# Rows of scale and shift spread by TensorE, sign tables in the gaps of a chain, ternaries as planned steps

## The chip, the core and the metric

The kernel runs on one core of a Trainium2 chip. The metric is device time in microseconds (us), median of the runs. Five engines work side by side, each through its own queue in order: TensorE (PE), VectorE (DVE), ScalarE (ACT), GpSimd (POOL) and SyncE (SP), which here issues nearly all transfers. They wait for each other on semaphores.

## What is computed

Two layers of a conditioned network over x, reshaped to 4 batches of 512 tokens and 256 channels, float32. In the first, weights are quantised to -1, 0, 1 and activations to 8 bits; scale, shift and gate come out of a chain of five such products on the condition vector:

```python
def _bitlinear(x, w, nw, b=None):
    xn = rmsnorm(x) * nw                        # activations: round to 8 bits, per token
    wq = clip(round(w / mean|w|), -1, 1) * mean|w|
    ...
params = _bitlinear(_rmsnorm(h, wr, 1e-06), wa4, na4, ba4)
s_msa, sc_msa, g_msa, s_mlp, sc_mlp, g_mlp = jnp.split(params, 6, axis=1)
mx = _layernorm(x) * (1 + sc_msa[:, None, :]) + s_msa[:, None, :]
i, f, g = bitlinear of mx with wi, wf, wg       # then a recurrent scan, wo
x = x + g_msa[:, None, :] * attn_out
mlp_in = _layernorm(x) * (1 + sc_mlp[:, None, :]) + s_mlp[:, None, :]
x = x + g_mlp[:, None, :] * _hgrn_mlp(mlp_in, wm1, nm1, wm2, nm2)
```

The second layer is 16-head attention and an MLP with scale, shift and gate of its own (ada).

## The kernel before

**Setup.** ScalarE sums the absolute values of each chain matrix as it lands (`abs_sums`), TensorE adds them over the partitions (`totals`), VectorE makes the mean (`mean_of`) and two sign tables for each matrix (`signs`). `quantise` makes a step's 8-bit vector, with two waits in its middle: for TensorE's column sum and for a power on GpSimd (`chain_rms`). wa4, the largest (12 tiles of 128x1536), comes in four loads; ScalarE makes signed tables of its first `ACT_TILES`, VectorE pairs of tables of the others (`signs_wa4`). Then come the main weights wf, wi, wg, wo (128x512 each), wm1 (128x4096) and wm2 (128x2048): `abs_sums`, `totals`, `means_of_layer`, and the ternaries themselves, by `ternary` on VectorE (two operations each) and by `act_ternary` on ScalarE.

TensorE's stream at the end of the chain is: ada products (`modulation1`), gate rows of layer 1, totals of the main weights, product with w_proj, `products(4)` with wa4, and 24 instructions that turn the parameters into rows of 4 batches. ScalarE copies these rows out, sends them to DRAM (`mod0_dram`), and SP reads them back with each row spread over 128 partitions (`mods_in`). The semaphores `mod0_ready` and `main_tern` hold the layers back until setup and ternaries are over.

**Layers.** A planner in the kernel (`plan`) simulates five engines. Each step has an engine, a cost and steps that it waits for; a step's level is the length of the path behind it plus a number from `RANK`, by section and batch. At each moment an idle engine takes the ready step of the highest level; it never keeps idle for one that is not ready yet. Steps of VectorE that are in `SHARED_PORT` and all steps of GpSimd are planned one at a time. `woven` then writes out each engine's stream in order of the planned times, so the order within an engine is fixed. Batch i uses slot i % 2 of the arena; x lies in three rooms. Steps of the start: `stats` (statistics), `rstd0` (root, on GpSimd), `norm_a` and `norm_b` (scale and shift, VectorE), `z_f` on VectorE, `z_i`, `z_g` on GpSimd, `amax`, `scale`, `round`, then `zf`, `pf` on TensorE, the silu `pi_` on ScalarE, `d1` and the scan `td_` on VectorE.

Of the kernel before, what the change touches and what calls it, by code (L numbers as in the profile page):

```python
# [69 lines left out]
for _n, _k in (("nf", DIM), ("ni", DIM), ("ng", DIM), ("no", DIM), ("gn", DIM), ("nm1", DIM), ("nm2", HID),  # L70
# [28 lines left out]
SHARED_PORT = frozenset(("norm_a", "norm_b", "z_f", "scale_f", "scale_i", "scale_g", "dscale_f", "dscale_ig", "dscale1", "dscale2", "dscale3", "d1", "z_o", "scales1", "add1", "norm1a", "norm1b", "z_m", "scales2", "yn3", "scales3",  # L99
# [7 lines left out]
    "in": "x_in mods_in stats rstd0 norm_a norm_b ssx rms0 z_f z_i z_g amax_f amax_i amax_g scale_f scale_i scale_g round_f round_i round_g dscale_f dscale_ig "  # L107
# [10 lines left out]
    "in": [244, 69, 19, 98],  # L118
    "out": [8, -2, 493, 496],
    "mlp": [-66, 58, 59, 97],  # L120
    "down": [332, -38, 147, 128],
    "qkv": [2, -133, 16, 63],
    "A": [11, -5, 12, 11],
    "B": [13, -4, 12, 14],
    "tail": [59, -13, 31, 413],
    "tail_mlp": [6, -41, 4, 59],
# [3 lines left out]
DRAINED = frozenset(("z_f", "scale_f", "scale_i", "d1", "z_o", "scales1", "dscale1", "add1", "norm1a", "norm1b", "z_m", "scales2", "dscale2", "scales3", "dscale3", "add2"))  # L130
# [30 lines left out]
def mixer_steps(i):  # L161
# [4 lines left out]
    sp("x_in", 0.43, *([(i - ROOMS, "out")] if i >= ROOMS else []), late=4.0)  # L166
# [5 lines left out]
    vec("norm_a", 1.67, ("mods_in",), *most)  # L172
    vec("norm_b", 1.67, ("rstd0",))
    act("ssx", 1.61, ("norm_b",))
    rms, pool_i, pool_g, vec_f, vec_i, vec_g, pe_f, pe_i, pe_g, act_f, act_i, act_g = (
# [4 lines left out]
    pool_g("z_g", 2.35, ("z_i",))  # L180
# [11 lines left out]
    two(act_f, "zf_", 0.6, *all_of, each=[("zf",)])  # L192
    two(pe_f, "pf", 0.44, ("zf_", 1), **product)
# [5 lines left out]
    two(pe_i, "pi", 0.44, ("zi_", 1), **product)  # L199
# [3 lines left out]
    two(pe_g, "pg", 0.44, ("zg_", 1), **product)  # L203
# [4 lines left out]
    two(vec, "td_", 1.22, ("tf_", 1), each=[("td",)])  # L208
# [14 lines left out]
    two(pe, "pw", 0.44, ("w_", 1), **product)  # L223
# [4 lines left out]
    vec("norm1a", 1.67)  # L228
# [11 lines left out]
    for t in range(TT):  # L240
        for h in range(2):
            pe("G", 0.44, *([("m_", 1), *([(s2, "fc2_", 1)] if i >= 2 else [])] if t + h == 0 else []), n=(t, h), late=0.35)
# [135 lines left out]
def plan():  # L378
# [17 lines left out]
    now, events = 0.0, [0.0]  # L396
# [31 lines left out]
    def ready(c, engine, key):  # L428
        if ready_at[c] is None:
            at = 0.0  # L430
# [136 lines left out]
def build(nc, d):  # L567
# [143 lines left out]
    at = place["pro_raw"][0]  # L711
# [3 lines left out]
    assert at <= place["pro_raw"][1]  # L715
# [92 lines left out]
    mod0_ready = sem("mod0_ready")  # L808
    main_tern = sem("main_tern")
# [69 lines left out]
    def _(sp):  # L879
# [21 lines left out]
        sp.wait_ge(rows_stored, 16)  # L901
        sp.wait_ge(prod_ready, 5)
        sp.dma_start(w_fc1, d["w_fc1"].rearrange("(k p) n -> p k n", p=P)).then_inc(ld_l1, 16)
        sp.dma_start(w_fc2, d["w_fc2"].rearrange("(k p) n -> p k n", p=P)).then_inc(ld_l1, 16)
        sp.wait_ge(gate_row_ready, 1)
        sp.dma_start(gate1_dram, gate_row).then_inc(rows_stored, 16)
        sp.wait_ge(abs_done, acol)

        def batch_in(i):
# [89 lines left out]
    def _(pool):  # L999
# [124 lines left out]
    def _(act):  # L1124
# [55 lines left out]
        act.wait_ge(setup_done, 1)  # L1180

# [166 lines left out]
        woven(*(c(i) for i in range(BATCH) for c in (mixer, input_f, input_i, input_g, hidden_gates, hidden_squares, keep_values, tail)),  # L1348
# [4 lines left out]
    def _(pe):  # L1353
        pe.wait_ge(ppre, 5 + len(epsilons))
        pe.wait_ge(consts, 2)
# [18 lines left out]
        def colsum_and_max(s, k):  # L1374
# [3 lines left out]
            colsum(k)  # L1378
            pe.wait_ge(zdiag_ready, s + 1)
# [36 lines left out]
        colsum_and_max(2, KA)  # L1416
        products(2)
        totals(["wa4"])
# [9 lines left out]

        pe.wait_ge(par_ready, 1)
# [4 lines left out]
        totals([n for n, _, _ in MAIN])  # L1434
        pe.wait_ge(ld_proj, 16)
        pe.wait_ge(bv_ready, 1)
        for k in range(CT):
# [726 lines left out]
```

## Time and profile before

| | us |
|---|---|
| median of 3 runs | 698.63 (698.2 to 698.83) |
| profiled execution | 698.6 |
| its span, first to last instruction | 696.7 |
| TensorE / VectorE / ScalarE / GpSimd busy | 548.8 / 495.0 / 413.1 / 136.6 |
| mean granted TensorE clock | 0.929 |

Times in the rows below count from the start of the span. A row of a timeline names start, duration, engine, line, operation, and in brackets the idle time before it and what ended it. A matmul's stated end is modelled.

### The profile page before, as it was taken

What the parts mean: (1) busy time and instruction counts of PE and PEld (TensorE: products, weight loads), DVE (VectorE), ACT (ScalarE), POOL (GpSimd) and SP (SyncE); (2) the same over time, 40 slices, a digit from 0 to 9 for tenths busy, and PEclk for the clock granted to TensorE, in tenths of its full rate; (3) what the DMA queues carried; (4) which work ended last, traced back from release to release, by engine and by line L of the source; (5) the groups of instructions that cost most, each with busy time, mean ns of one, the idle gap of its engine ahead of it and who ended that gap; (6) DMA issues with size and microseconds to landing.
All of it is one profiled execution on the core that took longest, in us unless ns stands there. A gap on an engine that the chain in (4) does not pass through costs nothing.

```text
span 696.7 us, 9498 instructions
## 1 busy us (share of the span) xinstructions
PE 548.8 (79%) x3106; PEld 307.5 (44%) x3117; DVE 495.0 (71%) x935; ACT 413.1 (59%) x785; POOL 136.6 (20%) x152
## 2 busy tenths in 40 slices
PE   0137804453378889999999979899989999999996
PEld 0136603342163612356465335666534423345575
DVE  1656838687898997668879997887999586753002
ACT  4679804474537338887376886753386568874310
POOL 1111014422527002023001441420132000001100
PEclk9999965695789959999999999999989999999999
DMA  7994370000001500153000400062001530000001
GB/s 290 417 375 182 134 253 1 0 2 0 0 1 54 191 34 2 52 153 114 8 2 0 141 1 1 16 179 82 1 18 44 161 117 2 1 2 0 1 1 60
DMA packets 26328, 53.95 MB, mean 77 GB/s; under 512 B 3856, under 2 KB 20244, under 8 KB 24360
## 3 DMA queue, kind: packets, MB, share of 16 engines
q1 hardware_dynamic: 25480, 52.53, 21.9%
q10 hardware_dynamic: 800, 0.81, 0.3%
q8 instruction: 26, 0.43, 0.3%
q14 instruction: 22, 0.18, 0.1%
HBM read 44.75 MB, written 8.45 MB: 76 GB/s over the span
## 4 chain that ended last, share of the span: by engine, by line
PE 54%; DVE 18%; issue 10%; ACT 6%; DVEq 4%; POOL 3%; DMA 2%; SPq 1%; ACTq 1%; POOLq 1%
PE ps L1491 11%; PE ps L1618 8%; PE ps L1649 7%; PE ps L1601 7%; PE ps L1575 6%; PE ps L1480 5%; DVE negm L2068 4%; PE ps L1467 3%; PE ps L1536 2%; DVE arena L1869 1%; DVE arena L1861 1%; DVE amax L1876 1%; DMA xx<-in_x 1%; DVE arena L1893 1%; PE ps L1396 1%
## 5 line engine op out<-in xcount | busy, mean ns | idle before, releaser
L2068 DVE TENSOR_REDUCE negm<-ps 128x2 f32<-128x1024 f32 x128 | 150.6, 1216 | 19.8 <-PE ps L1575 19.4
L1324 ACT ACTIVATE arena<-ps 128x512 f32<-128x512 f32 x256 | 134.6, 604 | 41.4 <-PE ps L1601 39.9
L1467 PE MATMUL ps<-ident,arena 128*128 128x128 f32 x320 | 48.0, 297 | 56.8 <-DVE arena L1893 42.6
L1601 PE MATMUL ps<-arena 99*128 99x512 bf16 x256 | 80.5, 395 | 1.7 <-ACT arena L1324 1.0
L1575 PE MATMUL ps<-arena 97*128 97x512 bf16 x256 | 75.6, 396 | 6.7 <-DVE negm L2068 3.8
L1618 PE MATMUL ps<-arena 128*32 128x512 f32 x512 | 71.7, 632 | 1.8 <-ACT arena L1324 1.6
L1467 PEld LDWEIGHTS ps<-ident,arena 128*128 128x128 f32 x320 | 40.5, 154 | 68.0 <-issue 29.3
L1649 PE MATMUL ps<-w_fc,arena 128*128 128x256 f32 x256 | 58.4, 379 | 0.1
L1491 PE MATMUL ps<-arena,w_fc 128*128 128x512 f32 x128 | 57.1, 593 | 0.9 <-ACT arena L1210 0.7
L2097 DVE TENSOR_TENSOR arena<-ps,gates 128x512 f32<-128x512 f32 x16 | 11.0, 687 | 59.2 <-PE ps L1649 41.5
L1649 PEld LDWEIGHTS ps<-w_fc,arena 128*128 128x128 f32 x256 | 48.4, 190 | 8.8 <-issue 1.3
L1601 PEld LDWEIGHTS ps<-arena 99*128 99x128 bf16 x256 | 22.5, 98 | 63.7 <-issue 29.3
L1345 ACT ACTIVATE arena<-ps,cols 128x512 f32<-128x512 f32 x32 | 22.0, 687 | 38.4 <-PE ps L1491 38.4
L1194 ACT ACTIVATE arena<-ps 128x512 bf16<-128x512 f32 x40 | 22.8, 607 | 35.6 <-PE ps L1467 35.5
L1575 PEld LDWEIGHTS ps<-arena 97*128 97x128 bf16 x256 | 22.6, 99 | 45.8 <-DVE negm L2068 14.4
L1141 ACT ACTIVATE xx<-arena 128x2048 bf16<-128x2048 f32 (+4 forms) x25 | 34.4, 1376 | 11.7 <-DMA arena<-in_wa 11.7
L1094 POOL TENSOR_TENSOR arena<-arena,rows 128x1024 f32<-128x1024 f32 x12 | 28.1, 2359 | 52.4 <-DVE arena L2034 52.4
L1480 PE MATMUL ps<-tern_all,arena 128*128 128x256 bf16 x256 | 33.6, 281 | 6.0 <-ACT arena L1194 4.0
L1491 PEld LDWEIGHTS ps<-arena,w_fc 128*128 128x128 f32 x128 | 24.1, 190 | 27.5 <-issue 25.5
L1184 ACT ACTIVATE arena<-arena 128x256 bf16<-128x256 f32 x48 | 19.4, 420 | 23.2 <-DVE arena L1869 17.7
L1480 PEld LDWEIGHTS ps<-tern_all,arena 128*128 128x128 bf16 x256 | 25.0, 100 | 15.0 <-issue 7.9
L1536 PE MATMUL ps<-tern_all,arena 128*128 128x512 bf16 x123 | 30.2, 388 | 1.7 <-ACT arena L1194 1.0
(191 smaller groups left out, 955.3 us busy)
## 6 DMA issues: line engine op xcount, KB each, us to landing
arena<-in_wa SPq DMA_DIRECT2D x4, 2304.0 KB, 22.9
arena<-kparts_scratch SPq DMA_DIRECT2D x48, 128.0 KB
arena<-qparts_scratch SPq DMA_DIRECT2D x48, 128.0 KB
arena<-mod_scratch SPq DMA_DIRECT2D x8, 384.0 KB, 5.4
kparts_scratch<-arena SPq DMA_DIRECT2D x24, 128.0 KB, 2.1
qparts_scratch<-arena SPq DMA_DIRECT2D x24, 128.0 KB, 2.1
arena<-in_wm SPq DMA_DIRECT2D x1, 2048.0 KB, 10.5
xx<-in_x SPq DMA_DIRECT2D x4, 512.0 KB, 8.6
```

What stands on the lines that cost most here:

```text
L1094: nc.gpsimd.tensor_tensor(sgate[s][t], y[s][:, t], rows[:, ROWS["nm2"][0]:ROWS["nm2"][1]], ALU.mult).then_inc(yn_ready[s], 1)
L1141: nc.scalar.activation(absjunk[:, c % 2, 0:e - a], flat[:, a:e], ACT.Abs, accum_out=asum[:, c:c + 1]).then_inc(abs_done, 1)
L1324: nc.scalar.activation(PR[s][:, n % 2, j, :], bank_of(i, "B", e), ACT.Exp).then_inc(bank_taken[BANK[i, "B", e]], 1)
L1467: last = nc.tensor.transpose(bank_of(i, name, c)[:, t * P:(t + 1) * P], src[:, t, c * P:(c + 1) * P], ident[:])
L1480: last = nc.tensor.matmul(bank_of(i, name, a)[:, (t % 2) * DIM:(t % 2 + 1) * DIM], xT[:, k, t * P:(t + 1) * P], w[:, k, :], start=k == 0, ...
L1491: last = nc.tensor.matmul(bank_of(i, name, n), w[:, k, n * P:(n + 1) * P], xT[:, k, :], start=k == 0, stop=k == CT - 1)
L1536: last = nc.tensor.matmul(bank_of(i, name, t, h), xq[s][:, 0, c, t * P:(t + 1) * P], tern["wm1"][:, c, at + h * 512:at + (h + 1) * 512], s ...
L1575: last = nc.tensor.matmul(banks_of(i, "A", k)[:, n % 2], QS[s][0:A_ROWS, h, t * P:(t + 1) * P], KS[s][0:A_ROWS, h, :], start=True, stop=True)
L1601: nc.tensor.matmul(bank_of(i, "B", e), KS[s][0:B_ROWS, h, kt * P:(kt + 1) * P], QS[s][0:B_ROWS, h, :], start=True, stop=True).then_inc(ban ...
L1618: last = nc.tensor.matmul(bank_of(i, "O", g)[32 * j:32 * j + 32], V[s][:, kt, g * HPG + j, :], PR[s][:, n % 2, j, :], start=kt == 0, stop= ...
L1649: last = nc.tensor.matmul(bank_of(i, "fc2", a)[:, (t % 2) * DIM:(t % 2 + 1) * DIM], gelu[s][:, k, t * P:(t + 1) * P], w_fc2[:, k, :], star ...
L2068: nc.vector.tensor_reduce(negm[:, s * HG + g, t, j:j + 2], banks_of(i, "A", k), AX.X, ALU.max, negate=True).then_inc(bank_taken[BANK[i, "A ...
```

## The change

1. **Chain.** `ACT_TILES` goes from 5 to 6; `signs_wa4` counts single operations, which stand in the waits of `quantise`; the mean of wa4 moves into the wait of step 2 and its totals beside that step's; the small silu comes after three loads of wa4.
2. **Rows.** For batches 0 and 1, TensorE multiplies each parameter column, spread to 128 columns, with the identity, so that the first half of the rows (shift, scale, gate of the mixer) stands on all partitions in PSUM; ScalarE copies it. The second half still goes by DRAM, as do both halves of batches 2 and 3.
3. **Ternaries.** They become steps `t_wf` to `t_wm1` of the schedule, counted by `tern_in` and `tern_wide`, and each product waits for its own. The raw main weights move to the end of their room, and steps that overwrite them wait.
4. **Order.** TensorE's totals of the main weights come last in the setup; the w_proj product goes ahead of the gate rows. x of batches 1 and 2 is loaded once all sums are done; w_qkv moves from ScalarE's queue to SP's. `RELEASE` gives the planner earliest times; `RANK` is new throughout.

```diff
-SIGNS = (1,1,2,2)
-ACT_TILES = 5
+GT_LT = 2
+ACT_TILES = 6
+SPREAD_BANKS = ((5, 4), (6, 7))
+RELEASE = {(0, "x_in"): 0.0, (0, "norm_a"): 2.5, (1, "stats"): 3.0, (1, "norm_a"): 6.0, (2, "stats"): 4.0, (0, "mods_in"): 11.0, (1, "mods_in"): 11.0}
-SHARED_PORT = frozenset(("norm_a", ...
+SHARED_PORT = frozenset(("t_wf", "t_wi", "t_wg", "t_wo", "norm_a", ...
 RANK = {
-    "in": [244, 69, 19, 98],
-    "out": [8, -2, 493, 496],
-    "mlp": [-66, 58, 59, 97],
...
+    "in": [363, 40, 24, 62],
+    "out": [-23, 155, 519, 304],
+    "mlp": [-142, -17, 13, 248],
...
+    if i == 0:
+        ternary, wide_ternary = chain("DVE", i), chain("ACT", i)
+        for name in ("t_wf", "t_wi", "t_wg", "t_wo"):
+            ternary(name, 1.3)
+        wide_ternary("t_wm2", 4.1)
+        for piece in range(4):
+            wide_ternary("t_wm1", 2.1, n=(piece,))
...
-    two(pe_f, "pf", 0.44, ("zf_", 1), **product)
+    two(pe_f, "pf", 0.44, ("zf_", 1), *after_ternary(("t_wf",)), **product)
...
         # SP
+        sp.wait_ge(abs_done, acol)
+        for i in range(1, ROOMS):
+            sp.dma_start(xr[i], ...).then_inc(x_loaded[i], 16)
         sp.wait_ge(prod_ready, 5)
...
-            for half in range(2):
+            for half in range(0 if i >= 2 else 1, 2):
...
         # ACT
-        for load in range(2):
-            abs_sums("wa4", load)
-        act.wait_ge(gate_in, 1)
-        nc.scalar.activation(sgc[:], gy[:, 0:KA, :], ACT.Silu).then_inc(silu_ready, 1)
-        for load in range(2, WA4_LOADS):
+        for load in range(WA4_LOADS):
+            if load == WA4_LOADS - 1:
+                act.wait_ge(gate_in, 1)
+                nc.scalar.activation(sgc[:], gy[:, 0:KA, :], ACT.Silu).then_inc(silu_ready, 1)
             abs_sums("wa4", load)
...
-        act.wait_ge(inv_ready, 2)
-        for n in ("wm1", "wm2"):
-            act_ternary(tern[n], raw[n], n).then_inc(main_tern, 1)
+        for i in range(2):
+            act.wait_ge(mods_spread, i + 1)
+            nc.scalar.activation(view(f"mods{i}")[:, 0:2 * DIM], ps[:, SPREAD_BANKS[i][0], :], ACT.Copy).then_inc(mods_copied, 1)
+            nc.scalar.activation(view(f"mods{i}")[:, 2 * DIM:3 * DIM], ps[:, SPREAD_BANKS[i][1], 0:DIM], ACT.Copy).then_inc(mods_copied, 1)
...
         # PE, behind products(4)
+        pe.wait_ge(par_ready, 2)
+        for i in range(2):
+            for k in range(3 * CT):
+                bank, at = SPREAD_BANKS[i][k // 4], k % 4 * P
+                last = nc.tensor.matmul(ps[:, bank, at:at + P], bcast(par[:, k, i], 1, P), ident[:], start=True, stop=True)
+            last.then_inc(mods_spread, 1)
         pe.wait_ge(row_copied, 1)
+        pe.wait_ge(gate_row_ready, 1)
         for half in range(2):
             ...
-        nc.tensor.matmul(small[:, 0:1], ones[:], ones[:, 0:1], start=True, stop=True).then_inc(mod0_ready, 1)
-        pe.wait_ge(ld_l1, 48)
+        pe.wait_ge(mods_copied, 4)
+        totals([n for n, _, _ in MAIN])
         pe.wait_ge(row_copied, 3)
-        pe.wait_ge(main_tern, len(MAIN))
...
         # DVE
-        vec.wait_ge(main_tern, len(MAIN))
+        def ternaries():
+            for n in ("wf", "wi", "wg", "wo"):
+                yield 0, "t_" + n
+                if n == "wf":
+                    means_of_layer()
+                    ...                          # the two operations on dq
+                ternary(n)
...
-            vec.wait_ge(mods_loaded[s], r * 16 + 16)
-            if i >= 2:
+            if i < 2:
+                vec.wait_ge(mods_copied, 2 * i + 1)
+            else:
...
-        woven(*(c(i) for i in range(BATCH) for c in (mixer, input_f, ...
+        woven(ternaries(), *(c(i) for i in range(BATCH) for c in (mixer, input_f, ...
```

## Rows read from the trace of the kernel before

**Rows 1.** The page, TensorE's busy tenths in 40 slices of 17.4 us
```profile
PE   0137804453378889999999979899989999999996
```

**Rows 2.** Busy time by stretch: stretch, length, engines' busy us (instructions), clock, DMA
```profile
90.00:100.00 10.00, 0.00 (x0) 0.00 (x0) 0.20 (x1) 0.00 (x0) 0.10 (x1) 0.60 0.78 247
```

**Rows 3.** Chain that ended last, in order of time: start, us, what
```profile
75.04 6.18 PE ps L1396 x228
...
82.79 5.29 PE ps L1446 x24
```

**Rows 4.** Timeline of VectorE: first normalisation of batch 0
```profile
99.80 1.40 DVE L1845 BATCH_NORM_STATS2 bst<-xx 128x6 f32<-128x256 f32 x4 [11.23 <-DMA xx<-in_x]
...
101.58 1.64 DVE L1861 SCALAR_TENSOR_TENSOR arena<-xx,mv,arena 128x256 f32<-128x256 f32 x4
103.25 1.67 DVE L1869 SCALAR_TENSOR_TENSOR arena<-arena,rstd 128x256 f32<-128x256 f32 x4
```

**Rows 5.** Timeline of ScalarE: the small silu, sums and signs of wa4
```profile
37.04 0.23 ACT L1160 ACTIVATE sgc<-gy 128x28 f32<-128x28 f32 x1 [3.82 <-DVE gy L1759]
...
41.58 1.89 ACT L1141 ACTIVATE xx<-arena 128x2048 bf16<-128x2048 f32 x1
...
48.81 1.57 ACT L1153 ACTIVATE arena<-arena,winv 128x1536 f32<-128x1536 f32 x1 [2.74 <-DVE winv L1684]
```

**Rows 6.** Timeline of SP's queue: the third load of wa4
```profile
9.32 1.62 SPq L890 DMA_DIRECT2D arena<-in_wa  x1
```

**Rows 7.** Transfers issued from 9.6 to 10.5 us, that load: KB, us to landing
```profile
arena<-in_wa SPq DMA_DIRECT2D x1, 2304.0 KB, 25.0
```

**Rows 8.** Timeline of VectorE: mean of wa4, column sums of the last step
```profile
48.12 0.17 DVE L1673 TENSOR_REDUCE wmean<-ps 128x1 f32<-128x12 f32 x1
...
57.00 1.01 DVE L1699 TENSOR_SCALAR arena<-arena,winv 128x1536 bf16<-128x1536 f32 x1
57.93 0.20 DVE L1734 TENSOR_REDUCE c_ss<-ps 128x4 f32<-128x48 f32 x1
59.60 0.21 DVE L1801 TENSOR_TENSOR nmT_room<-nmT_room,c_r 128x48 f32<-128x48 f32 x1 [1.47 <-POOL c_r L1022]
```

**Rows 9.** Timeline of TensorE: gate rows and totals of the main weights
```profile
70.47 1.87 PE L1432 MATMUL ps<-ident,mod1T 128*4 128x128 f32 x8 [0.65 <-DVE mod1T L1809]
72.65 0.60 PE L1365 MATMUL ps<-nmT_room,ones 128*128 128x7 f32 x2 [0.30 <-ACT xx L1141]
```

**Rows 10.** Timeline of VectorE: means, next operation, one ternary and the next
```profile
74.17 0.34 DVE L1675 TENSOR_SCALAR wmean<-ps 128x1 f32<-128x1 f32 x4
...
75.27 1.02 DVE L1698 TENSOR_SCALAR arena<-arena,winv 128x1536 bf16<-128x1536 f32 x1
...
78.22 0.47 DVE L1708 TENSOR_SCALAR tern_all<-arena,winv 128x512 bf16<-128x512 f32 x1
...
79.44 0.48 DVE L1708 TENSOR_SCALAR tern_all<-arena,winv 128x512 bf16<-128x512 f32 x1
```

**Rows 11.** Timeline of VectorE: operations beside GpSimd's, and d1 of batch 0
```profile
110.11 2.29 DVE L1883 SCALAR_TENSOR_TENSOR qscale<-ainv,rlimit 128x4 f32<-128x4 f32 x1 [0.23 <-POOL rlimit L1052]
...
128.30 1.22 DVE L1876 TENSOR_REDUCE amax<-arena 128x4 f32<-128x1024 f32 x1 [2.81 <-POOL arena L1069]
129.44 2.21 DVE L1961 SCALAR_TENSOR_TENSOR arena<-arena 128x1024 f32<-128x1024 f32 x1
```

**Rows 12.** Timeline of ScalarE: wide ternaries, silu of batch 0
```profile
75.18 3.71 ACT L1153 ACTIVATE arena<-arena,winv 128x4096 f32<-128x4096 f32 x1 [2.11 <-DVE winv L1692]
...
82.58 1.99 ACT L1153 ACTIVATE arena<-arena,winv 128x2048 f32<-128x2048 f32 x1
...
122.83 1.57 ACT L1203 ACTIVATE arena<-ps,dscale 128x256 f32<-128x256 f32 x4
```

**Rows 13.** Timeline of GpSimd: products of batch 0 with ni and ng
```profile
105.00 3.38 POOL L1064 TENSOR_TENSOR arena<-arena,rows 128x1024 f32<-128x1024 f32 x1 [1.71 <-DVE arena L1869]
...
110.04 2.34 POOL L1069 TENSOR_TENSOR arena<-arena,rows 128x1024 f32<-128x1024 f32 x1
```

More of the change, by code:

```diff
@@ L106 @@
 SECTIONS = {
-    "in": "x_in mods_in stats rstd0 norm_a norm_b ssx rms0 z_f z_i z_g amax_f amax_i amax_g scale_f scale_i scale_g round_f round_i round_g dscale_f dscale_ig "
+    "in": "t_wf t_wi t_wg t_wo t_wm2 t_wm1 x_in mods_in stats rstd0 norm_a norm_b ssx rms0 z_f z_i z_g amax_f amax_i amax_g scale_f scale_i scale_g round_f round_i round_g dscale_f dscale_ig "
           "zf zf_ zi zi_ zg zg_ pf pf_ pi pi_ pg pg_ tf tf_ d1 td td_ gsg",
@@ L222, in mixer_steps @@
     two(act, "w_", 0.6, each=[("w",)])
[L223 removed]
+    two(pe, "pw", 0.44, ("w_", 1), *after_ternary(("t_wo",)), **product)
     two(vec, "pw_", 0.88, each=[("pw",)])
@@ L710, in build @@
     raw["wa4"] = view("pro_wa4").rearrange("p (k n) -> p k n", k=KM)
-    at = place["pro_raw"][0]
+    at = place["pro_raw"][1] - sum(k * m for _, k, m in MAIN)
     for n, k, m in MAIN:
@@ L1180, in _ @@
         act.wait_ge(setup_done, 1)
+        def ternaries():
+            flat = {n: (tern[n].rearrange("p k n -> p (k n)"), raw[n].rearrange("p k n -> p (k n)")) for n in ("wm1", "wm2")}
+            yield 0, "t_wm2"
+            act.wait_ge(inv_ready, 2)
+            act_ternary(*flat["wm2"], "wm2").then_inc(tern_wide, 1)
+            for piece in range(4):
+                yield 0, "t_wm1", piece
+                act_ternary(*(v[:, piece * HID:(piece + 1) * HID] for v in flat["wm1"]), "wm1").then_inc(tern_wide, 1)
         def square_sums(out, in_, junk):
@@ L1378, in colsum_and_max @@
             colsum(k)
+            if beside:
+                totals([beside])
             pe.wait_ge(zdiag_ready, s + 1)
@@ L1415, in _ @@
         totals(["wa3"])
-        colsum_and_max(2, KA)
+        colsum_and_max(2, KA, "wa4")
         products(2)
-        totals(["wa4"])
         colsum_and_max(3, CT)
@@ L1427, in _ @@
         modulation1(range(ADA_CUTS[1], KM)).then_inc(prod_ready, 1)
+        pe.wait_ge(ld_proj, 16)
+        pe.wait_ge(bv_ready, 1)
+        for k in range(CT):
+            last = nc.tensor.matmul(ps[0:BATCH, 3, 0:DIM], bv4[:, k], w_proj[:, k], start=k == 0, stop=k == CT - 1)
+        last.then_inc(bvp_ready, 1)
         pe.wait_ge(par_ready, 1)
@@ L1433, in _ @@
         last.then_inc(rows_ready, 1)
[L1434 to L1437, printed above, removed]
-            last = nc.tensor.matmul(ps[0:BATCH, 3, 0:DIM], bv4[:, k], w_proj[:, k], start=k == 0, stop=k == CT - 1)
-        last.then_inc(bvp_ready, 1)
-        products(4)
+        products(4)
+        pe.wait_ge(par_ready, 2)
[4 more added lines that the diff above has]
+            last.then_inc(mods_spread, 1)
         pe.wait_ge(row_copied, 1)
-        pe.wait_ge(par_ready, 2)
+        pe.wait_ge(gate_row_ready, 1)
         for half in range(2):
@@ L1482, in by_token, with by_channel @@
                 last.then_inc(bank_full[BANK[i, name, a]], 1)
-        def by_channel(i, name, n, w, xT, *before):
+        def by_channel(i, name, n, w, xT, *before, ready=None, count=0):
             yield i, name, n
+            if i < 1 and ready is not None:
+                pe.wait_ge(ready, count)
             for unit in before:
@@ L1547, in mixer @@
                 last.then_inc(bank_full[BANK[i, "ty", k]], 1)
-            yield from by_token(i, "pm", xq2[s], tern["wm2"], KH, *(("ty", k) for k in range(KH)))
+            yield from by_token(i, "pm", xq2[s], tern["wm2"], KH, *(("ty", k) for k in range(KH)), wide=1)
             yield from turned(i, "xt", xn1[s], xn_ready[s], r * 3 + 3)
             for c in range(CT):
-                yield from by_channel(i, "k", c, w_qkv[:, 1], hT[s], ("xt", 0), ("xt", 1))
+                yield from by_channel(i, "k", c, w_qkv[:, 1], hT[s], ("xt", 0), ("xt", 1), ready=ld_l1, count=48)
                 yield from by_channel(i, "q", c, w_qkv[:, 0], hT[s])
@@ L1637, in tail @@
             for m in range(KH):
-                yield from by_channel(i, "fc1", m, w_fc1, hT2[s], ("n", 0), ("n", 1))
+                yield from by_channel(i, "fc1", m, w_fc1, hT2[s], ("n", 0), ("n", 1), ready=ld_l1, count=48)
             per = 2 * KH // FC2_CUTS
```

152 lines of the change are left out of this document (81 added, 71 removed).

## The prediction

> **What bounds it now.** I read three views in order. First the page's forty slices: from about 261 us (slice 15) TensorE is nearly always at nine tenths or more, so from there the time is TensorE's work [rows 1]. What can be won lies ahead of that, and what an early microsecond is worth is how much sooner batch 0 reaches its attention. Second, the busy time by stretch: from 90 to 100 us TensorE, ScalarE and GpSimd do nothing and VectorE 0.20 us [rows 2]; the setup is over and the layers have not begun. Third, the chain of waits, which says why: 228 products of the last chain layer (6.18 us from 75.04), 24 instructions that turn the rows of scale and shift (5.29 us from 82.79), and then their way through DRAM and the load of x for batch 1 [rows 3]. VectorE's queue holds the statistics of batch 1 ahead of the first normalisation of batch 0, so it sits 11.23 us on that load; batch 0's norm_a starts at 101.58 and its norm_b ends at 104.92 [rows 4]. After that VectorE's own order carries the path.
>
> **The profiled execution** is 698.6 us, of which 696.7 us are the span; it agrees with the median of the runs (698.63), so changes are counted from 698.6.
>
> **Part 1, the conditioning chain.** Four edits, each by one row.
> - The small silu now stands behind three loads of wa4 and not two. It ran at 37.04 [rows 5]. The third load was issued at 9.32 [rows 6] and landed 25.0 us later [rows 7], at 34.3; the sums of a load take 4.4 us (silu at 37.04, its 0.14 us off, to the next load's first sum at 41.58, rows 5 again). The silu can then start at 38.7: plus 1.7 us, on the path, since VectorE waits for it.
> - The mean of wa4 took VectorE from 48.12 [rows 8] to 48.81, where ScalarE's sign work starts on it [rows 5]. It moves into that step's wait for GpSimd's power, which is 1.47 us in the last step's row [rows 8]: minus 0.7. The wait is its cover; if the sums of wa4 came after it, the step would be late by as much. The fourth load's sums start no later than today's 41.58 and so end by 46.0, their total by 46.6, about where the wait ends: late by 0.6 at the worst. As the third load's sums now run ahead of the silu, the fourth's can start sooner, so I take nothing.
> - One sign operation (1.01 us, 0.93 from start to start) less stands ahead of the column sums at 57.93, and the second one goes where VectorE waits 1.47 us for GpSimd [rows 8]: minus 0.8. The other single sign operations lie in gaps of that size: nothing.
> - Behind the chain TensorE no longer waits for the sums of the main weights (0.30 idle and 0.60 of totals), and the product with w_proj goes into the 0.65 us that it idled ahead of the gate rows [rows 9]: minus 1.4. Twelve of the 228 products go (6 sign tiles on ScalarE, not 5): 6.18 x 12/228, minus 0.3. The sixth tile ends on ScalarE at about 65, before its use.
>
> Together +1.7 - 0.7 - 0.8 - 1.4 - 0.3: the parameters are ready 1.5 us earlier, and TensorE starts at 81.3 where it started at 82.79.
>
> **Part 2, rows made by TensorE.** For batches 0 and 1, 24 instructions spread the parameters over the partitions. No row shows this form; the nearest is the same count with the same 128 moving columns, 5.29 us [rows 3]. Bounds 2.6 (twice the rate) and 10.6 (weight loads not hidden); I take 5.3, as the form differs only in the width of its weights. ScalarE's first copy (0.6, as every 128x512 copy out of PSUM here) gives batch 0 its rows at about 84.7: DRAM is out of the path, and x of batches 1 and 2 is issued at about 73, so the wait of 11.23 us goes too. The layer-1 weights and w_qkv, now behind these on SP's queue, and the second half of the rows, still by DRAM, are first wanted after 150 us: nothing.
>
> **Part 3, the ternaries as steps, and the new wait.** This decides the case. TensorE's total over the main weights moves behind the spread, behind all 24 row turns and behind the four copies, as it writes a bank that the spread uses. So it comes at 81.3 + 5.3 + 5.3 + 0.6 = 92.5. The step t_wf, which now holds the means, waits for it, and the planner puts t_wf first on VectorE: at its time 0 that step is ready, the statistics only 0.1 later (x_in's signal), and it takes what is ready. Behind t_wf in the queue are both statistics and norm_a of batch 0. ScalarE stands as well: t_wm2 needs the same means. The rows that are there at 84.7 are not used before 92.5.
>
> From 92.5: means 1.1 (74.17 to 75.27) and two small operations 0.4; t_wf 1.2 (78.22 to 79.44) [rows 10]; statistics 1.8, norm_a 1.65, the statistics of batch 1 1.8 (they fit where GpSimd makes the root), norm_b 1.67 [rows 4]. Sum: norm_b ends at 102.1 instead of 104.92, **2.8 us earlier**, out of the 17 that the parts promise.
>
> Three ternaries (wi, wg, wo, 1.2 each) come into the next 30 us of VectorE. wo falls into the 2.81 us in which it waited before 128.30 [rows 11]. Of wi and wg I put one on the path (bounds none and both, and more in the rival below): plus 1.2. On ScalarE the wide ternaries are 7.4 us for wm1 (75.18 to 82.58) and half of that for wm2 [rows 12]; from 93.6 they have until 102 free, and the rest lies in the waits for TensorE: nothing, up to 2.1 (one piece) where a piece starts just ahead of an evacuation.
>
> **Part 4, new ranks, so a new order everywhere.** One place of the old order is plainly bad. ScalarE's silu of batch 0 (122.83, 1.57 us [rows 12]) is done at 124.4, yet d1, which needs it, starts at 129.44, as the maximum of batch 1's third input stands ahead of it and waits 2.81 us for GpSimd [rows 11]: 5.0 us. The ranks now set batch 0 further ahead of batch 1 in "in" (363 to 40, before 244 to 69). Bounds 0 and 5; I take 2, less than half, because a new order has places of its own. Past 261 us the slices leave room for a few us either way (three of them are at 7 or 8 tenths, 17.4 us each) [rows 1]: I take 0, bounds minus 5 and plus 5.
>
> Sum: 698.6 - 2.8 + 1.2 - 2.0 = **695.0 us**.
>
> **A rule against the change.** GpSimd's product with ni took 3.38 us, the next one 2.34 [rows 13]; VectorE's scale at 110.11, of four elements to a partition, took 2.29 us, until that 2.34 us product was over, and the d1 at 129.44 took 2.21 [rows 11]. So a VectorE operation with two operands in SBUF stands still while GpSimd works. All four ternaries ran before 86 us, when GpSimd had nothing to do. The Trainium skill, page "SBUF — State Buffer", section "Who interferes with whom", says that a VectorE instruction with two SBUF inputs and a GpSimd instruction that reads SBUF exclude each other for the whole instruction, whichever came first. The trace agrees (2.29 us for four elements). By that rule the moved ternaries cost what the second rival below says.
>
> **The rivals.**
> - *The wait doesn't stand first* (0.08): if statistics and norm_a ran ahead of t_wf, norm_b would end near 88, and the ternaries, ready from 95, would still come before the first product (11.6 us behind norm_b: 99.6). Gain 17 less the 2.4 us of wi and wg, less what waits for the means: about 686. Against it: the planner's rule above.
> - *The ternaries meet GpSimd, slower* (0.22): wi and wg both on the path, 2.4, and one or both held by a product of 2.3: 4.7 to 7.0 against the 2.8 gained, and the new order gives nothing. 698.6 - 2.8 + 4.7 or 7.0 = 700.5 to 702.8; I say 701. It decides from 2.8 us of ternary time on the path. For it: VectorE is the fullest engine there. Against: the planner lets nothing of VectorE marked as sharing run while GpSimd does, and wi, wg, wo are marked.
> - *The start gains, the rest gives it back* (0.15): batch 0 is early, but the new order of the later batches costs the 3.6: 698.5.
> - *The later order gains as well* (0.10): minus 4 more: 691.
>
> **How the numbers follow.** The forecast has 0.45 and by itself a range of 691 to 699. A measurement of this kernel tells 0.2%, 1.4 us, from nothing: faster is under 697.2, slower over 700.0. Faster: 0.08 + 0.10 + 0.39 of the forecast's 0.45 = 0.57. Within: 0.06 of it and 0.12 of the third rival, 0.18. Slower: 0.22 + 0.03 = 0.25. The range leaves out the first rival and the upper end of the second, about 0.16: 687 to 702.
>
> **What would show it.** In the profile after: the totals of the main weights on TensorE near 92.5, VectorE idle from about 82.5 until then with t_wf's means as the first thing after it, and norm_b of batch 0 ending near 102. The small silu near 38.7 and the spread starting near 81.3, 24 instructions in 5.3 us, test parts 1 and 2. A ternary of over 1.5 us, or a GpSimd product of over 3, beside each other tests the second rival; d1 less than 3 us behind its silu tests part 4. I am wrong if VectorE normalises before 90 us, or if TensorE's slices after 261 us change by more than the start does.

## The result: slower, and the profile after

The changed kernel takes **708.92 us** (708.05 to 709.65) where the kernel before takes 698.41 in the same comparison: ratio 1.016 [1.014, 1.0181]. The forecast was 695.0. The profiled execution has a span of 706.3 us (before 696.7) and a mean granted clock of 0.913 (before 0.929).

The start first. TensorE's timeline of the changed kernel, behind the products of the last chain layer:

```profile
81.96 4.35 PE L1469 MATMUL ps<-ident,nmT_room 128*128 128x128 f32 x24 [1.49 <-DVE nmT_room L1860]
86.24 2.78 PE L1475 MATMUL ps<-ident,nmT_room 128*4 128x128 f32 x24
88.96 0.39 PE L1388 MATMUL ps<-nmT_room,ones 128*128 128x7 f32 x2
```

The spread of the rows begins 0.8 us before the point at which the row turns began [rows 3]; the row turns that follow take 2.78 us and not 5.29, and the totals of the main weights come at 88.96. ScalarE's timeline has the small silu, the signs of wa4 (48.81 in [rows 5]) and the first copy of the rows:

```profile
38.56 0.21 ACT L1177 ACTIVATE sgc<-gy 128x28 f32<-128x28 f32 x1
...
46.34 1.57 ACT L1170 ACTIVATE arena<-arena,winv 128x1536 f32<-128x1536 f32 x1 [1.39 <-DVE winv L1719]
...
84.93 0.60 ACT L1188 ACTIVATE arena<-ps 128x512 f32<-128x512 f32 x1 [9.47 <-PE ps L1469]
```

VectorE's timeline, from its last operation on the gate rows to d1 of batch 0:

```profile
82.29 0.68 DVE L1865 TENSOR_TENSOR arena<-arena 4x512 f32<-4x512 f32 x1
89.45 0.35 DVE L1710 TENSOR_SCALAR wmean<-ps 128x1 f32<-128x1 f32 x4 [6.49 <-PE ps L1388]
...
91.04 0.49 DVE L1743 TENSOR_SCALAR tern_all<-arena,winv 128x512 bf16<-128x512 f32 x1
91.61 0.75 DVE L1744 SCALAR_TENSOR_TENSOR tern_all<-arena,whalf,tern_all 128x512 bf16<-128x512 f32 x1
92.28 1.40 DVE L1884 BATCH_NORM_STATS2 bst<-xx 128x6 f32<-128x256 f32 x4
...
97.62 1.64 DVE L1908 SCALAR_TENSOR_TENSOR arena<-arena,rstd 128x256 f32<-128x256 f32 x4
...
105.71 2.29 DVE L1922 SCALAR_TENSOR_TENSOR qscale<-ainv,rlimit 128x4 f32<-128x4 f32 x1
...
112.34 0.48 DVE L1743 TENSOR_SCALAR tern_all<-arena,winv 128x512 bf16<-128x512 f32 x1
112.91 0.75 DVE L1744 SCALAR_TENSOR_TENSOR tern_all<-arena,whalf,tern_all 128x512 bf16<-128x512 f32 x1
...
119.97 1.22 DVE L2004 SCALAR_TENSOR_TENSOR arena<-arena 128x1024 f32<-128x1024 f32 x1
```

VectorE waits 6.49 us for the totals, and t_wf's means are the first thing behind them. norm_b of batch 0 ends at 99.26 where it ended at 104.92 [rows 4]; d1 is at 119.97 where it was at 129.44 [rows 11]. Batch 0 is 9.5 us ahead there. Now the point that decides what such a lead is worth: VectorE's first maximum of attention, line 2068 before and line 2111 after. The kernel before, then the changed one:

```profile
236.61 12.54 DVE L2068 TENSOR_REDUCE negm<-ps 128x2 f32<-128x1024 f32 x11 [0.43 <-PE ps L1575]
```

```profile
225.85 0.75 DVE L2101 SCALAR_TENSOR_TENSOR arena<-ps,cols,mask 128x512 bf16<-128x512 f32 x1 [5.43 <-PE ps L1524]
...
240.72 2.35 DVE L2111 TENSOR_REDUCE negm<-ps 128x2 f32<-128x1024 f32 x2
```

The lead is gone: 4.1 us late. Busy time by stretch (columns as in [rows 2]: TensorE's products, its weight loads, VectorE, ScalarE and GpSimd, then TensorE's granted clock, the DMA share and GB/s) shows how, from the end of norm_b to that maximum and then for two late stretches. Before:

```profile
104.90:236.60 131.70, 73.80 (x400) 52.57 (x404) 109.46 (x222) 71.41 (x174) 51.98 (x49) 0.78 0.07 22
500.00:520.00 20.00, 16.63 (x70) 4.95 (x68) 19.17 (x27) 18.33 (x32) 8.80 (x6) 0.83 0.00 1
520.00:540.00 20.00, 19.81 (x139) 10.60 (x138) 18.27 (x32) 12.82 (x25) 4.64 (x5) 1.00 0.18 53
```

After:

```profile
99.30:240.70 141.40, 78.75 (x401) 53.73 (x404) 113.35 (x227) 75.80 (x178) 51.57 (x50) 0.74 0.07 23
500.00:520.00 20.00, 12.79 (x79) 9.79 (x79) 15.89 (x31) 5.26 (x7) 1.07 (x4) 0.79 0.40 126
520.00:540.00 20.00, 18.49 (x58) 9.02 (x60) 17.39 (x22) 4.78 (x7) 3.56 (x3) 0.78 0.24 79
```

The stretch became 9.7 us longer: VectorE works 3.9 us more in it (three ternaries are 3.7) and stands idle 28.05 us and not 22.24, 5.8 more. Its longest wait, 5.43 us for TensorE, ends at 225.85; the longest of the kernel before in its stretch is 4.38 (for TensorE, until 174.34). From 500 to 540 us TensorE is busy 31.28 us at a clock of 0.79 and 0.78; before, 36.44 us at 0.83 and 1.00. The end is late by 9.6 us of span. So the time was lost twice: 4.1 up to the attention, 5.5 behind it.

### The profile page after: what moved, and what is told of

The parts are those of the page before. It is cut to its first block, busy times and chain, and to the rows that moved or that the text cites. A ratio compares the mean times of both kernels' runs of the same rounds, so it can differ in the third digit from the quotient of the medians.

```text
span 706.3 us, 9562 instructions
## 1 busy us (share of the span) xinstructions
PE 554.6 (79%) x3116; PEld 314.1 (44%) x3127; DVE 492.5 (70%) x933; ACT 420.4 (60%) x797; POOL 139.8 (20%) x152
## 4 chain that ended last, share of the span: by engine, by line
PE 58%; DVE 17%; issue 12%; ACT 5%; DVEq 4%; POOL 3%; POOLq 1%; ACTq 0%
PE ps L1524 12%; PE ps L1653 8%; PE ps L1684 8%; PE ps L1636 7%; PE ps L1610 6%; PE ps L1511 5%; DVE negm L2111 4%; PE ps L1494 3%; ACT arena L1226 2%; PE ps L1571 1%; PE ps L1581 1%; DVE amax L1915 1%; DVE arena L2077 1%; PE ps L1429 1%; DVE arena L1932 1%
## 5 line engine op out<-in xcount | busy, mean ns | idle before, releaser
L1494 PE MATMUL ps<-ident,arena 128*128 128x128 f32 x320 | 51.0, 309 | 48.0 <-DVE arena L1932 38.0
L1610 PE MATMUL ps<-arena 97*128 97x512 bf16 x256 | 78.0, 399 | 10.2 <-DVE negm L2111 9.0
L1636 PE MATMUL ps<-arena 99*128 99x512 bf16 x256 | 78.6, 389 | 0.1
L1653 PE MATMUL ps<-arena 128*32 128x512 f32 x512 | 69.0, 608 | 3.3 <-ACT arena L1347 3.2
L1494 PEld LDWEIGHTS ps<-ident,arena 128*128 128x128 f32 x320 | 42.9, 160 | 60.2 <-issue 23.6
L1511 PE MATMUL ps<-tern_all,arena 128*128 128x256 bf16 x256 | 35.8, 294 | 7.8 <-ACT arena L1217 4.3
L1524 PE MATMUL ps<-arena,w_qkv 128*128 128x512 f32 x64 | 33.7, 659 | 1.1 <-ACT arena L1233 1.1
```

The costliest lines, as they stand in the source:

```text
L1494: last = nc.tensor.transpose(bank_of(i, name, c)[:, t * P:(t + 1) * P], src[:, t, c * P:(c + 1) * P], ident[:])
L1511: last = nc.tensor.matmul(bank_of(i, name, a)[:, (t % 2) * DIM:(t % 2 + 1) * DIM], xT[:, k, t * P:(t + 1) * P], w[:, k, :], start=k == 0, ...
L1524: last = nc.tensor.matmul(bank_of(i, name, n), w[:, k, n * P:(n + 1) * P], xT[:, k, :], start=k == 0, stop=k == CT - 1)
L1610: last = nc.tensor.matmul(banks_of(i, "A", k)[:, n % 2], QS[s][0:A_ROWS, h, t * P:(t + 1) * P], KS[s][0:A_ROWS, h, :], start=True, stop=True)
L1636: nc.tensor.matmul(bank_of(i, "B", e), KS[s][0:B_ROWS, h, kt * P:(kt + 1) * P], QS[s][0:B_ROWS, h, :], start=True, stop=True).then_inc(ban ...
L1653: last = nc.tensor.matmul(bank_of(i, "O", g)[32 * j:32 * j + 32], V[s][:, kt, g * HPG + j, :], PR[s][:, n % 2, j, :], start=kt == 0, stop= ...
```

## The experiments

Two theories stood against each other. **W** (work): all that VectorE does between its first statistics and the attention is one piece of work; the change moves means and ternaries into it, so the earlier start is eaten. **O** (order): the new ranks give an order that loses time at places that have nothing to do with the moved work.

All kernels in one table. "First maximum" is the start of the row shown above, in each one's trace; "rest" is the span less that. The marker is one step and not all of the work, but it separates start and order well. Each ratio is to the runs of the kernel before in the same comparison. Their medians go from 696.60 to 698.41, so a difference of under 2 us between kernels of different comparisons says nothing.

| kernel | median us | ratio to before | first maximum | rest |
|---|---|---|---|---|
| before | 698.41 | | 236.6 | 460.1 |
| x early alone | 689.38 | 0.9893 [0.9869, 0.9918] | 228.0 | 459.7 |
| x early and rows | 687.08 | 0.9860 [0.9834, 0.9886] | 225.1 | 459.7 |
| the same and the chain | 686.56 | 0.9845 [0.9816, 0.9874] | 225.4 | 458.0 |
| the same, no wait for ScalarE | 683.74 | 0.9806 [0.978, 0.9832] | 223.4 | 458.0 |
| the same, searched ranks | 681.36 | 0.9762 [0.9744, 0.9781] | 223.3 | 455.8 |
| before, searched ranks | 694.06 | 0.9951 [0.9932, 0.9969] | 234.9 | 456.9 |
| before, one rank changed | 711.47 | 1.0184 [1.0152, 1.0217] | 236.5 | 473.5 |
| after | 708.92 | 1.016 [1.014, 1.0181] | 240.7 | 465.6 |
| after, ranks of before | 705.19 | 1.0124 [1.0098, 1.0149] | 233.5 | 469.7 |
| after, ternaries twice | 713.57 | 1.0247 [1.0216, 1.0277] | 244.8 | 466.3 |
| after, searched ranks | 693.43 | 0.9935 [0.9914, 0.9955] | 233.4 | 458.8 |
| the same, totals early | 689.54 | 0.9882 [0.9863, 0.99] | 231.7 | 456.1 |

"Searched" means: single ranks changed at random, and a change kept where the kernel's own planner gave a plan no longer than the one so far. Such an order is improved, not the best one, and each kernel was run with one of them.

### 1. The changed kernel with the ranks of before

```diff
 RANK = {
-    "in": [363, 40, 24, 62],
+    "in": [244, 69, 19, 98],
...
```

> The changed kernel with the planner's ranks of the kernel before; all else is the change. Theory O (the new ranks give an order that hands back batch 0's lead): d1 of batch 0 stays near 120 us, the lead of some 9 us lasts until batch 0's attention, and the time falls from 708.9 to 693-699. Theory W (VectorE is the bound from its first statistics until batch 0's attention, so the work that now lies behind 89 us, statistics and ternaries of some 9 us, fills what the earlier norm gave, whatever the ranks): the lead at d1 is lost again by batch 0's last layer norm, and the time stays at 704-710.

705.19 us, in W's range. The first maximum is 3.1 us ahead of before, so the start, with all the work moved into it, is worth 3.1. But the rest is 469.7, the longest but one in the table: between 560 and 580 us TensorE's clock is 0.74 and it is busy 18.20 us.

```profile
560.00:580.00 20.00, 18.20 (x76) 4.14 (x75) 15.14 (x16) 9.93 (x20) 0.00 (x0) 0.74 0.17 50
```

W gave the time but not this place, which lies more than 440 us behind the last of the moved ternaries on VectorE (it ends at 118). So the total had come out for a reason that W doesn't have, and order was still open.

### 2 and 3. The parts alone, in the kernel before

In both, the ternaries stay in the setup and the ranks are those of before.

```diff
 # x early alone
         sp.wait_ge(rows_stored, 16)
+        sp.wait_ge(abs_done, acol)
+        for i in range(1, ROOMS):
+            sp.dma_start(xr[i], ...).then_inc(x_loaded[i], 16)
         sp.wait_ge(prod_ready, 5)
 # and for "x early and rows", as in the change:
+            for k in range(3 * CT):
+                bank, at = SPREAD_BANKS[i][k // 4], k % 4 * P
+                last = nc.tensor.matmul(ps[:, bank, at:at + P], bcast(par[:, k, i], 1, P), ident[:], start=True, stop=True)
```

> The kernel before with x of batches 1 and 2 loaded as soon as the sums are done, nothing else. The rows still go by DRAM: issued at 89.5, landed about 5.4 later, so norm_a starts near 95 in place of 101.6 and the time is about 692 if the start passes through whole (theories O and W), 698 if not. Together with the run on rows it splits the 11 us into x and rows.

> The kernel before with the rows of batches 0 and 1 made by TensorE and x of batches 1 and 2 loaded early; ternaries stay in the setup, ranks and steps of the layers are as before. norm_b of batch 0 should end near 94 in place of 104.9 (statistics from 86.7, two statistics 3.6, norm_a and norm_b 3.3). Theories O and W alike: nothing of VectorE's work moves behind that point and the order of the layers is unchanged, so the whole 11 us come out at the end, 686-690. If something else than this start sets batch 0's attention (a load, the second half of the rows, the clock), 695-699.

689.38 and 687.08 us. The first is some 3 us below the 692 that I expected, as the rows landed sooner (norm_a at 93.38, not 95); the second is within its range. VectorE's timeline of the kernel with x early alone, then of the one with the rows:

```profile
93.38 1.67 DVE L1862 SCALAR_TENSOR_TENSOR arena<-xx,mv,arena 128x256 f32<-128x256 f32 x4 [3.15 <-DMA arena<-mod_scratch]
```

```profile
86.79 1.41 DVE L1860 BATCH_NORM_STATS2 bst<-xx 128x6 f32<-128x256 f32 x4 [1.30 <-ACT tern_all L1159]
...
92.12 1.67 DVE L1884 SCALAR_TENSOR_TENSOR arena<-arena,rstd 128x256 f32<-128x256 f32 x4 [0.18 <-POOL rstd L1042]
```

The wait of 11.23 us in [rows 4] was the load of x, and two loads issued earlier (batches 1 and 2) remove it: norm_b at 95.08 for 103.25. What is left, 3.15 us on the rows' way through DRAM, TensorE's rows remove: norm_b at 92.12. That lead of 11.1 us is 11.5 at the first maximum, and the rest is within 0.4 us of before. With the order of the layers kept and no work added behind the start, an early microsecond comes through whole.

### 4. The changed kernel with three ternaries made twice

```diff
+                if n != "wf":
+                    then(nc.vector.tensor_scalar(tern[n], raw[n], ...))
+                    then(nc.vector.scalar_tensor_tensor(tern[n], raw[n], ...))
                 ternary(n)
```

> The changed kernel with the ternaries of wi, wg and wo made twice (3.7 us more of VectorE between 112 and 121 us). Theory W: every microsecond of VectorE there is one at the end, 708.9 + 3.7 = 712-713. Theory O: VectorE's waits at 121-130 (2.7, 0.8 and 0.6 us) swallow most of it, 709-711.

713.57 us. The added work, 3.7 us (three times 0.48 and 0.75), moves d1 from 119.97 to 124.12 and the first maximum by 4.1; the median is 4.65 higher, 713.57 where W said 712 to 713. In VectorE's timeline no pair is longer for its neighbours:

```profile
112.30 0.48 DVE L1878 TENSOR_SCALAR tern_all<-arena,winv 128x512 bf16<-128x512 f32 x1
112.87 0.75 DVE L1879 SCALAR_TENSOR_TENSOR tern_all<-arena,whalf,tern_all 128x512 bf16<-128x512 f32 x1
...
124.12 1.22 DVE L2008 SCALAR_TENSOR_TENSOR arena<-arena 128x1024 f32<-128x1024 f32 x1
```

So W holds for its own part: in this order, VectorE's work in this stretch costs its full time.

### 5. The changed kernel with a third set of ranks

```diff
 RANK = {
-    "in": [363, 40, 24, 62],
+    "in": [416, 71, 19, 98],
...
```

> The changed kernel (rows, chain, ternaries as steps of the schedule) with a third set of ranks, found by going on from the ranks of before; nothing else differs. With the ranks of before it took 705.2 us: its first attention was 3.1 us ahead of the kernel before, and about 9 us were lost between 535 and 632 us, where TensorE's granted clock was 0.87 for 1.00 in one stretch. Theory O (the order that the ranks give is what loses the late part, in both sets tried): with an order that doesn't break there the start of 3 us comes through, 705.2 - 9 = 696, and 690 to 699 with what another order gives or takes in the middle. Theory W alone (the ternaries and means on VectorE behind 89 us, and what they shift, hold all of the loss whatever the order): 703 to 708, with a stretch of low clock or of idle TensorE late again.

**693.43 us**: the same work, the same waits, 15.5 us less. This is O's number, and W alone is out. Busy time by stretch, as above:

```profile
100.50:233.40 132.90, 81.28 (x404) 55.04 (x405) 113.90 (x229) 75.46 (x178) 51.78 (x50) 0.73 0.08 26
...
520.00:540.00 20.00, 20.00 (x128) 10.09 (x127) 17.26 (x30) 13.42 (x25) 4.64 (x5) 1.00 0.18 56
```

From the end of norm_b (100.5) to the first maximum VectorE does about the same work as in the changed kernel (113.90 us, there 113.35) but is idle for 19.0 us and not 28.05, with no wait over 2.5; and TensorE is full at a clock of 1.00 from 520 to 540.

### 6. One rank of the kernel before

```diff
-    "B": [13, -4, 12, 14],
+    "B": [13, -4, 12, 24],
```

> Kernel before with one rank changed and no work added or taken away: the fourth number of B is 24 for 14, which reorders TensorE's instructions only from the last fifth of its list on. Theory O (the order alone is worth as much as is missing): the trace is that of before up to about 500 us, and the time is 5 to 12 us longer, 702 to 709, with TensorE idle or at a lower clock in a late stretch. Theory W alone (order is second to the work at the start): within 1.5 us of before, 695 to 699.

711.47 us, ratio 1.0184 [1.0152, 1.0217]: not a microsecond of work is added, the first maximum is where it was, and the kernel is as slow as the changed one. That is O, and more than the 702 to 709 that I gave it. The place is one wait of TensorE, in its timeline:

```profile
669.94 1.97 PE L1467 MATMUL ps<-ident,arena 128*128 128x128 f32 x8 [6.85 <-DVE arena L1854]
```

and in the busy time by stretch:

```profile
665.00:670.00 5.00, 0.06 (x1) 0.07 (x2) 3.30 (x13) 0.00 (x0) 1.25 (x3) 0.81 0.00 0
670.00:675.00 5.00, 4.08 (x11) 2.67 (x12) 0.00 (x0) 2.84 (x3) 2.31 (x1) 0.50 0.00 0
675.00:680.00 5.00, 5.00 (x9) 1.98 (x8) 0.00 (x0) 1.38 (x2) 0.00 (x0) 0.66 0.00 0
680.00:685.00 5.00, 5.00 (x13) 2.22 (x12) 0.00 (x0) 1.94 (x3) 0.00 (x0) 1.00 0.00 0
```

The kernel before has there:

```profile
660.00:680.00 20.00, 20.00 (x82) 15.36 (x81) 0.69 (x1) 2.75 (x4) 0.00 (x0) 1.00 0.00 1
```

With the changed rank TensorE has nothing to do there but wait for VectorE's last normalisation (line 1854, at 668.50); behind the idle time its clock is at 0.50, the lower level of 1.2 GHz, and full again only by 680. The wait is 6.85 of the 13.3 us that the span is longer; the lower clock adds to it, as eight of these instructions take 1.97 us there and took 1.04 at 656.87. In the kernel before TensorE is busy at least 18.72 us of each 20 between 520 and 680.

### 7 and 8. The chain, and a setup that doesn't wait for ScalarE

```diff
 # the chain: as in the change, on top of x early and rows
-SIGNS = (1,1,2,2)
-ACT_TILES = 5
+GT_LT = 2
+ACT_TILES = 6
 # without the wait, on top of that: ScalarE copies the rows between wm1 and wm2, and
-        vec.wait_ge(main_tern, len(MAIN))
-        pool.wait_ge(mod0_ready, 1)
-        pool.wait_ge(main_tern, len(MAIN))
```

> As the kernel with the rows alone (687.1), plus the edits of the conditioning chain alone: silu behind three loads, mean of wa4 and sign operations in the gaps, sums of the main weights off TensorE's path ahead of the rows. In the changed kernel the spread began 0.8 us earlier by them (81.96 for 82.79), where I forecast 1.5. If 0.8 us is what the chain gives: 686 to 687, not to be told from the rows alone; if 1.5: 685 to 686. If the sign operations and the later silu hold VectorE elsewhere: 688 or more.

> Kernel before, its order of the layers unchanged, with the rows by TensorE, x loaded early, the edits of the conditioning chain, and all ternaries left in the setup; ScalarE copies the rows between its two wide ternaries, and neither VectorE nor GpSimd waits for these. The rows alone gave 687.1 (norm_b at 92.1). Theory W: norm_b of batch 0 starts at 88 to 91, and each microsecond of that comes through, as all work of VectorE stays behind or ahead of it together: 684 to 687. Theory O has nothing against it, since the order stays; a rival that a later stretch is by then bound by something that doesn't start earlier gives 687 to 689.

686.56 us with the chain: nothing to be told from the rows alone, and the first maximum isn't earlier (225.4 for 225.1); the spread even starts at 83.02, where it starts at 82.79 with the rows alone. 683.74 without the wait, and a first maximum 2.0 us earlier. VectorE's timeline of the latter shows where the ternaries lie when they are in the setup (the first and the last pair, and the statistics):

```profile
76.21 0.49 DVE L1721 TENSOR_SCALAR tern_all<-arena,winv 128x512 bf16<-128x512 f32 x1
76.79 0.75 DVE L1722 SCALAR_TENSOR_TENSOR tern_all<-arena,whalf,tern_all 128x512 bf16<-128x512 f32 x1
...
84.83 0.75 DVE L1722 SCALAR_TENSOR_TENSOR tern_all<-arena,whalf,tern_all 128x512 bf16<-128x512 f32 x1
...
86.04 1.41 DVE L1860 BATCH_NORM_STATS2 bst<-xx 128x6 f32<-128x256 f32 x4
91.24 1.67 DVE L1884 SCALAR_TENSOR_TENSOR arena<-arena,rstd 128x256 f32<-128x256 f32 x4
```

They stand beside TensorE's products and spread, where VectorE has nothing else to do, and the statistics start at 86.04. norm_b starts at 91.24, just behind the 88 to 91 that I expected, and 0.9 us ahead of the rows alone; the first maximum gains more than that. In the changed kernel the statistics start at 92.28 and three ternaries come behind them.

### 9. The totals ahead of the row turns

In the changed kernel with searched ranks:

```diff
             last.then_inc(mods_spread, 1)
+        pe.wait_ge(mods_copied, 2)
+        totals([n for n, _, _ in MAIN])
         pe.wait_ge(row_copied, 1)
...
         pe.wait_ge(mods_copied, 4)
-        totals([n for n, _, _ in MAIN])
```

> The changed kernel with the third set of ranks (693.4 us), and TensorE's totals over the main weights ahead of the row turns: they wait for the two copies of batch 0's rows and not for all four. In its trace those copies end at 86.2 and the totals run at 90.20, with VectorE idle for 7.32 us until 90.70. So VectorE's means should start near 87, 3.7 us earlier, with the order of the layers the same. Theory W (VectorE's queue from its first statistics to batch 0's attention is one piece of work, and what it starts earlier the whole kernel ends earlier): 689 to 691, the first attention near 229.7 for 233.4. Rival (the early stretch waits by then on GpSimd, ScalarE or TensorE, and so the start is not what counts): 692 to 695.

689.54 us. TensorE's timeline, and VectorE's, first in the kernel with the totals last and then in this one:

```profile
87.17 0.28 PE L1388 MATMUL ps<-nmT_room,ones 128*128 128x7 f32 x2
87.38 2.78 PE L1477 MATMUL ps<-ident,nmT_room 128*4 128x128 f32 x24
```

```profile
90.70 0.35 DVE L1710 TENSOR_SCALAR wmean<-ps 128x1 f32<-128x1 f32 x4 [7.32 <-PE ps L1388]
```

```profile
87.56 0.35 DVE L1711 TENSOR_SCALAR wmean<-ps 128x1 f32<-128x1 f32 x4 [4.11 <-PE ps L1388]
...
95.74 1.64 DVE L1909 SCALAR_TENSOR_TENSOR arena<-arena,rstd 128x256 f32<-128x256 f32 x4
```

VectorE's means start 3.1 us earlier (87.56 for 90.70) and the time falls by 3.9: the wait for the totals was on the path. Only 1.7 us of it stand at the first maximum, 231.7 and not the 229.7 that I expected. The rest of the span is 2.7 us shorter as well (456.1 for 458.8), and where that comes in wasn't separated.

### 10 and 11. Both kinds of kernel with searched ranks

No new code: the kernel before, and the kernel without the wait, each with one and the same set of ranks found for the planner that they share.

> Control for the third set of ranks: the kernel before, with ranks found for its own steps by the same search, and nothing else. If the search is what made the changed kernel faster than before (and not the change), then it gives the old kernel some 5 us as well: 691 to 695. If the old order was about as good as such a search finds: 696 to 700, and the changed kernel's 693.4 is the change's own gain of 4 to 5 us.

> Rows by TensorE, x early, chain edits, ternaries left in the setup (683.7 us with the ranks of before), now with the same searched ranks as the control. Theory W: with both kernels searched, the ternaries in the setup keep their advantage over ternaries as steps (10 us at the first attention: 223.4 for 233.4), so this stands 8 to 11 us below the searched changed kernel (693.4), and differs from 683.7 as the control differs from before: 677 to 684. Rival (a searched order hides the moved ternaries): 686 or more.

694.06 and 681.36 us. The search gives the old kernel 3 to 4 us (0.9951), so the changed kernel's 693.43 is **no gain of the change**: with one searched order each, it stands level with before. The ternaries in the setup, with rows, x early and chain, stand 12.1 us below it, a little more than the 8 to 11 expected. The ternaries are not all that lies between these two: the place of the totals is 3.9 us of it by experiment 9, and the load of w_qkv on SP's queue, `RELEASE`, the place of the raw weights and the two searched orders differ too, which no run takes apart. 681.36 is the fastest kernel of the study, 2.4% below before.

## Why the prediction was wrong

**The step that failed is Part 4**, "minus 2" for the new ranks and "I take 0" past 261 us. Measured against the searched order on the same work, the new ranks cost 7.3 us up to the first maximum (240.7 for 233.4) and 6.8 behind it (465.6 for 458.8), 14.1 of span and 15.5 in the medians. Against the ranks of before on the same work (experiment 1) they cost 7.2 up to the first maximum, but behind it the ranks of before lose even more: 469.7, where these lose 465.6 and the kernel before needs 460.1. So the late part, which I put at nothing, lost 9.6 and 5.5 us under two orders of the changed steps, and under the third it lost nothing (458.8). I had judged the ranks by one bad place of the old order. That place was mended as foreseen: d1 starts right behind the silu that it waits for (over at 119.82, d1 starts at 119.97), 9.5 us ahead. So the sign that I had named for Part 4, d1 less than 3 us behind its silu, was met while Part 4 failed: it tested one place, not the order. The lead was spent later, and the bounds of 5 us for the late part were too narrow: one rank of the kernel before was worth 13 us there.

The rest, point by point:
- **What bounds it** was right: where the order was kept and no work added, the lead at norm_b came through whole (11.1 us, then 11.5 at the first maximum, and 11.9 of the span).
- **Part 1**: 0.8 us at the spread where I had 1.5, and less in most other traces: with the chain's edits the spread starts between 81.94 and 83.02, and without them TensorE starts its spread or row turns between 82.64 and 82.79. The silu's place was right (38.56 for 38.7), and the mean of wa4 came sooner than I counted (signs at 46.34). Alone the chain wasn't to be told from nothing.
- **Part 2**: 4.35 us for the spread where I had 5.3, though the same 24 instructions took up to 5.49 in the other traces; the row turns behind it, which I left at 5.3, took 2.78.
- **Part 3**: the mechanism was right, a new wait with t_wf first behind it. Its place was 3.5 us too late (totals at 88.96, not 92.5), as the row turns took half the time that I gave them and ScalarE's copies ran beside them; with the same code and other ranks the totals came at 90.20 and 90.36. That is why norm_b ended at 99.26 and not 102.1. But the ternaries were undersized: 1.2 us "on the path", where the doubled ones moved the first maximum by 4.1 for 3.7 of work. The wait of 2.81 us [rows 11] that was to hide wo is still there (2.65, before 130.04), but all three ternaries run ahead of it, at 112 to 117. Start and ternaries together I had at minus 1.6; with the ranks of before in both kernels the first maximum says minus 3.1. That the sum comes near is partly luck: the start gained more than I said, and the ternaries took more.
- **The rivals.** That the wait doesn't stand first fell. Of "the ternaries meet GpSimd, slower" the first half, wi and wg both on the path, was nearer the truth than the one that I put there. The meeting itself didn't come: the four ternaries took 0.48 and 0.75 us each, as before. The rule itself was seen again, a 2.29 us `qscale` of four elements at 105.71 beside this product in GpSimd's timeline:

```profile
105.64 2.34 POOL L1086 TENSOR_TENSOR arena<-arena,rows 128x1024 f32<-128x1024 f32 x1
...
120.13 3.27 POOL L1079 TENSOR_TENSOR arena<-arena,rows 128x1024 f32<-128x1024 f32 x1 [12.15 <-DVE arena L1908]
```

 The second product started beside d1 (119.97) and took 3.27 us, where the same line took 2.35 at 99.34. The ternaries at 112 to 117 lie between the two, and paid nothing. By the Trainium skill, page "SBUF — State Buffer", section "Who interferes with whom", a VectorE instruction with two SBUF inputs and a GpSimd instruction that reads SBUF contend for an exclusive lock; the 2.29 us agree with that. "The start gains, the rest gives it back" was the right kind of rival with far too small a price, 3.6 us where it was some 14, and half of that was lost ahead of the first maximum and not in the later batches.

What stays open: which single exchange of steps loses the time in the changed kernel's order. The traces show the waits (5.43 us at 225.85; TensorE from 500 to 540), and other ranks remove the loss, but no run mended one of these places alone. Nor did a run test the w_qkv load or `RELEASE` alone.

## What to carry to other kernels

An order found by search fits the steps that it was found for: when steps change, search again for both kernels before judging the change, since here one rank moved the time by 13 us and the change itself, with one searched order for each kernel, by nothing. A cost moved out of idle time into the queue of the engine that bounds a stretch can be paid in full, however well it fits beside its neighbours: here 3.7 us of added work moved the first maximum by 4.1. Test the parts of a change alone: two loads issued earlier gave 1.1% here, and the parts around them hid it.

## What was not expected of the hardware

The 24 row turns took 5.28 us before and 2.78 after. Busy time by stretch has the granted clock at 1.00 for both. Before:

```profile
82.70:85.40 2.70, 2.61 (x13) 1.61 (x14) 2.47 (x6) 2.63 (x2) 0.00 (x0) 1.00 0.00 0
85.40:88.20 2.80, 2.80 (x14) 1.52 (x13) 1.41 (x5) 2.01 (x3) 0.00 (x0) 1.00 0.66 226
```

After, the spread's first and last part and the row turns:

```profile
82.00:84.00 2.00, 2.00 (x9) 2.00 (x10) 0.90 (x2) 0.00 (x0) 0.00 (x0) 0.50 1.08 374
84.00:86.20 2.20, 2.20 (x17) 2.12 (x15) 0.00 (x0) 0.87 (x2) 0.00 (x0) 0.79 1.04 329
86.20:89.10 2.90, 2.90 (x28) 2.15 (x26) 0.00 (x0) 1.67 (x3) 0.00 (x0) 1.00 0.07 25
```

After, the spread's own instructions take 0.22 us each while the clock is at 0.50, the lower level, and the row turns 0.12 each at 1.00. The row turns before take 0.22 each at a recorded 1.00: they are as long as such instructions are at the lower level, and the record of the clock doesn't show it. The idle time ahead of them (1.58 us) doesn't fix their length. Behind the same idle time, and with no spread, the same 24 took 4.43 us in the kernel with x early alone and 4.14 in the one before with searched ranks, and there the pace rises within the burst, from 5 to 7 instructions a us to 9 or 10. Behind the spread they took 2.78 to 3.01 us in every trace. What sets the moment at which the pace rises, and why the record says 1.00 ahead of it, stays open.
